# Inputs of the first eight heads packed in one array, one transfer a head or pair of heads, and new orders of work

## The edit

The host now packs, for each of the 128 partitions, one row: k of head 0, the 16 skip weights, the matrix of head 0, and then k and matrix of head 1, of head 2 and so on to head 7. The matrices of these heads are written out in full by the host. k of head 0 is one transfer and is issued first; skip weights and matrix of head 0 are the second; head 1 is the third; then heads 2 and 3, 4 and 5, 6 and 7 in one transfer each. The broadcast of the skip weights on ScalarE's queue goes, so tile 0 of `x` is first there. `x` is laid out by partition. Two waits of SyncE between its loads go. The call lists of SyncE, GpSimd, ScalarE, VectorE and TensorE have new orders; the operations, their shapes and their number on the engines stay as they were.

```diff
+K_COLS = HALVES * EXT * B
+HEAD_COLS = K_COLS + L
+def k_begin(n):
+    return n * HEAD_COLS + (H if n else 0)
+def matrix_begin(n):
+    return k_begin(n) + K_COLS + (0 if n else H)
...
+        heads_sb = sb("heads_sb", [P, H + DIRECT * HEAD_COLS])
+        k_ext = sb("k_ext", [P, H - DIRECT, K_COLS])
-        skip_all = sb("skip_all", [P, H])
...
+        def k_of(n, half):
+            if n < DIRECT:
+                return view(heads_sb[:, :], k_begin(n) + half * EXT * B, [[1, EXT * B]])
+            return k_ext[:, n - DIRECT, half * EXT * B:(half + 1) * EXT * B]
+        def toeplitz_of(n):
+            if n < DIRECT:
+                return heads_sb[:, matrix_begin(n):matrix_begin(n) + L]
+            return toeplitz[:, n - DIRECT, :]
...
 # SyncE
+            def load_heads(begin, end, done):
+                sp.dma_start(heads_sb[:, begin:end], heads[:, begin:end]).then_inc(done, 16)
-            load_direct(0, 1, direct_loaded[0])
-            load_k(0, 1, k_loaded[0])
-            load_k(1, 2, k_loaded[1])
-            load_direct(1, 2, direct_loaded[1])
+            load_heads(0, K_COLS, first_k_loaded)
+            load_heads(K_COLS, k_begin(1), heads_loaded[0])
+            load_heads(k_begin(1), k_begin(2), heads_loaded[1])
             load_x(1, 2, x_loaded[1])
-            load_k(2, 4, k_loaded[2])
-            load_direct(2, 4, direct_loaded[2])
+            load_heads(k_begin(2), k_begin(4), heads_loaded[2])
             load_x(2, 4, x_loaded[2])
-            load_k(4, 8, k_loaded[3])
-            sp.wait_ge(direct_loaded[1], 16)
-            load_direct(4, 6, direct_loaded[3])
-            load_direct(6, 8, direct_loaded[4])
-            sp.wait_ge(direct_loaded[2], 16)
-            load_k(8, 12, k_loaded[4])
+            load_heads(k_begin(4), k_begin(6), heads_loaded[3])
+            load_heads(k_begin(6), k_begin(8), heads_loaded[4])
+            load_k(8, 12, k_loaded[0])
             load_x(4, TILES, x_loaded[3])
...
 # GpSimd
-            pool.wait_ge(k_loaded[2], 16)
+            pool.wait_ge(heads_loaded[2], 16)
             pairs(2, 0, 1)
+            root_q(1)
             pairs(2, 1, 2)
-            root_q(1)
+            root_q(2)
             pairs(3, 0, 1)
             pairs(3, 1, 2)
-            pool.wait_ge(k_loaded[3], 16)
+            pool.wait_ge(heads_loaded[3], 16)
             pairs(4, 0, 2)
-            root_q(2)
             root_q(3)
...
 # ScalarE
-            act.dma_start(skip_all[:, :], skip.rearrange("h a -> (h a)").partition_broadcast(P)).then_inc(skip_loaded, 16)
-            act.dma_start(x_sb[:, 0, :], x[0:P, :]).then_inc(x_loaded[0], 16)
+            act.dma_start(x_sb[:, 0, :], x[:, 0, :]).then_inc(x_loaded[0], 16)
...
 # VectorE
-            dve.wait_ge(k_loaded[0], 16)
+            dve.wait_ge(first_k_loaded, 16)
             all_products(0, 0, 1)
-            dve.wait_ge(anti_ready, 1)
-            dve.wait_ge(skip_loaded, 16)
-            dve.wait_ge(direct_loaded[0], 16)
-            direct(0)
             all_products(0, 1, 2)
             dve.wait_ge(x_loaded[0], 16)
             stats_of_q(0)
             moments_of_q(0)
-            dve.wait_ge(k_loaded[1], 16)
+            variance_of_q(0)
+            dve.wait_ge(anti_ready, 1)
+            dve.wait_ge(heads_loaded[0], 16)
+            direct(0)
+            dve.wait_ge(heads_loaded[1], 16)
+            direct(1)
             all_products(1, 0, 1)
-            variance_of_q(0)
-            dve.wait_ge(direct_loaded[1], 16)
-            direct(1)
-            all_products(1, 1, 2)
             dve.wait_ge(x_loaded[1], 16)
             stats_of_q(1)
+            all_products(1, 1, 2)
             shift_of_q(0)
             moments_of_q(1)
-            dve.wait_ge(direct_loaded[2], 16)
+            variance_of_q(1)
+            dve.wait_ge(heads_loaded[2], 16)
             direct(2)
-            variance_of_q(1)
-            direct(3)
...
 # host
-    rows = np.asarray(x).reshape(B, TILES, TILE_HEADS, C, L).transpose(1, 3, 0, 2, 4).reshape(TILES * P, L)
+    rows = np.asarray(x).reshape(B, TILES, TILE_HEADS, C, L).transpose(3, 0, 2, 1, 4).reshape(P, TILES, L)
+    spread = taps[:DIRECT, 1 + np.arange(P)[:, None] + np.arange(L)[None, :]].transpose(1, 0, 2)
+    heads = np.concatenate([k[:, :DIRECT], spread], axis=2).reshape(P, DIRECT * HEAD_COLS)
+    heads = np.concatenate([heads[:, :K_COLS], np.broadcast_to(skips.reshape(1, H), (P, H)), heads[:, K_COLS:]], axis=1)
```

More of the change, by code:

```diff
@@ L71, in up_lanes, with build @@
     return slice(0, P) if t < FULL else slice(TAIL, P)
-def build(nc, x, ctx_ext, taps, skip, wg_t, s_gate, wu_t, s_up, wd_t, s_down, taps_pad, out):
+def build(nc, x, heads, ctx_ext, taps, skip, wg_t, s_gate, wu_t, s_up, wd_t, s_down, taps_pad, out):
     with ExitStack() as ctx:
@@ L300, in _ @@
         def _(sp):
-            def load_direct(first, last, done):
-                src = bass.AP(taps.tensor, first * (P + L) + 1, [[1, P], [P + L, last - first], [1, L]])
-                sp.dma_start(toeplitz[:, first:last, :], src).then_inc(done, 16)
+            def load_heads(begin, end, done):
+                sp.dma_start(heads_sb[:, begin:end], heads[:, begin:end]).then_inc(done, 16)
             def load_toeplitz(first, last, done):
                 src = bass.AP(taps_pad.tensor, first * (P + L) + 1, [[1, P], [P + L, last - first], [1, L]])
-                sp.dma_start(toeplitz[:, first:last, :], src).then_inc(done, 16)
+                sp.dma_start(toeplitz[:, first - DIRECT:last - DIRECT, :], src).then_inc(done, 16)
             def load_k(first, last, done):
-                sp.dma_start(k_ext[:, first:last], ctx_ext[:, first:last]).then_inc(done, 16)
+                first, last = first - DIRECT, last - DIRECT
+                sp.dma_start(k_ext[:, first:last, :], ctx_ext[:, first:last, :]).then_inc(done, 16)
             def load_x(first, last, done):
-                sp.dma_start(x_sb[:, first:last, :],
-                             x[first * P:last * P, :].rearrange("(t p) l -> p t l", p=P)).then_inc(done, 16)
+                sp.dma_start(x_sb[:, first:last, :], x[:, first:last, :]).then_inc(done, 16)
             def store(i, r):
@@ L373, in pairs @@
             def pairs(n, first, last):
-                k = k_ext[:, n, first:last, :]
+                k = k_of(n, first)
                 halves = last - first
@@ L398, in _ @@
             root_q(0)
-            pool.wait_ge(k_loaded[2], 16)
+            pool.wait_ge(heads_loaded[2], 16)
             pairs(2, 0, 1)
+            root_q(1)
             pairs(2, 1, 2)
-            root_q(1)
+            root_q(2)
             pairs(3, 0, 1)
             pairs(3, 1, 2)
-            pool.wait_ge(k_loaded[3], 16)
+            pool.wait_ge(heads_loaded[3], 16)
             pairs(4, 0, 2)
-            root_q(2)
             root_q(3)
             pairs(5, 0, 2)
+            pool.wait_ge(heads_loaded[4], 16)
             pairs(6, 0, 2)
             pairs(7, 0, 2)
-            pool.wait_ge(k_loaded[4], 16)
+            root_q(4)
+            pool.wait_ge(k_loaded[0], 16)
             pairs(8, 0, 2)
-            pairs(9, 0, 2)
             merge_front(nc.gpsimd, 2)
-            root_q(4)
             root_f(0)
             root_q(5)
+            root_f(1)
+            pairs(9, 0, 2)
             pairs(10, 0, 2)
-            root_f(1)
+            merge_front(nc.gpsimd, 3)
             pairs(11, 0, 2)
             root_q(6)
-            merge_front(nc.gpsimd, 3)
-            pool.wait_ge(k_loaded[5], 16)
+            pool.wait_ge(k_loaded[1], 16)
             pairs(12, 0, 2)
             root_f(2)
-            pairs(13, 0, 2)
             merge_front(nc.gpsimd, 4)
             low(0, 0)
+            root_q(7)
+            pairs(13, 0, 2)
             root_f(3)
-            root_q(7)
+            pairs(14, 0, 2)
             low(0, 1)
             low(0, 2)
-            pairs(14, 0, 2)
+            merge_front(nc.gpsimd, 5)
+            root_f(4)
             low(0, 3)
-            merge_front(nc.gpsimd, 5)
+            merge_front(nc.gpsimd, 6)
             low(0, 4)
-            root_f(4)
-            merge_front(nc.gpsimd, 6)
             pairs(15, 0, 2)
@@ L447, in _ @@
             root_f(6)
+            low(1, 4)
             add(0, 0)
-            low(1, 4)
             root_f(7)
-            add(0, 1)
             low(2, 0)
             low(2, 1)
+            add(0, 1)
+            low(2, 2)
             add(1, 0)
-            low(2, 2)
             add(1, 1)
@@ L538, in _ @@
             norm_q(0)
-            act.wait_ge(k_loaded[2], 16)
+            act.wait_ge(heads_loaded[2], 16)
             squares(2)
@@ L542, in _ @@
             squares(3)
-            norm_q(1)
-            act.wait_ge(k_loaded[3], 16)
+            act.wait_ge(heads_loaded[3], 16)
             squares(4)
             squares(5)
+            norm_q(1)
+            act.wait_ge(heads_loaded[4], 16)
             squares(6)
@@ L549, in _ @@
             evict_q(1)
```

(195 more changed lines are left out.)

26 lines of the change are left out of this document (12 added, 14 removed).

## The computation

```python
# first layer, q = layernorm(x), k = v = ctx_2048, D_HEAD = 8
kv = jnp.einsum('bhil,bhjl->bijhl', k_, v_)
y = irfft(rfft(kv, n=2 * L) * rfft(ssm_kernel, n=2 * L), n=2 * L)[..., :L]   # causal convolution
out = y + kv * D[None, None, None, :, None]
out = jnp.einsum('bijhl,bhil->bjhl', out, q_)
x = x + out
# second layer, on layernorm(x)
W = (wq - 128.0) * scale[:, None]
x = x + down(silu(gate(x)) * up(x))          # 256 -> 704 -> 256
```

## The kernel as it stood

| what | before |
|---|---|
| time, median of 2 runs | 78.59 us (78.29 to 78.88) |
| time of the profiled execution | 78.36 us |
| its span | 76.6 us |
| TensorE (PE) busy | 70.6 us, 92% |
| VectorE (DVE) busy | 64.2 us, 84% |
| GpSimd (POOL) busy | 54.9 us, 72% |
| ScalarE (ACT) busy | 46.7 us, 61% |
| matmuls of the feed-forward's gate and up, busy | 21.6 us |
| HBM read | 7.12 MB |
| mean granted TensorE clock | 0.998 |

### One profiled run, no edit

The page is one execution under the profiler, slowest core; times in us unless marked ns, Lnnn a source line. Parts: engine busy times, 40 slices in busy tenths (PEclk is TensorE's granted clock), DMA queues, the critical chain, the costliest instruction groups (busy, mean ns, idle before and its releaser), DMA issues.

```text
span 76.6 us, 1495 instructions
## 1 busy us (share of the span) xinstructions
PE 70.6 (92%) x469; PEld 56.6 (74%) x469; DVE 64.2 (84%) x191; ACT 46.7 (61%) x115; POOL 54.9 (72%) x73
## 2 busy tenths in 40 slices
PE   4979997999999999999999999999999999999920
PEld 3635535678788777787888797988897989899810
DVE  0058699999999999899999998999999993786760
ACT  0600467376769588976967468746767798765400
POOL 5003689699999899199899949459627899939230
PEclk9999999999999999999999999999999999999999
DMA  0597999999999100000000000000000222200404
GB/s 7 117 238 218 392 315 312 303 394 411 332 380 285 39 0 0 0 0 4 4 9 0 0 0 0 0 0 0 0 9 4 69 69 69 69 9 0 137 0 137
DMA packets 7304, 8.29 MB, mean 108 GB/s; under 512 B 992, under 2 KB 6400, under 8 KB 7296
## 3 DMA queue, kind: packets, MB, share of 16 engines
q1 hardware_dynamic: 6912, 8.00, 32.6%
q10 hardware_dynamic: 384, 0.19, 0.9%
HBM read 7.12 MB, written 1.07 MB: 107 GB/s over the span
## 4 chain that ended last, share of the span: by engine, by line
PE 63%; DVE 18%; DMA 7%; SPq 3%; ACT 2%; issue 2%; DVEq 0%; ACTq 0%
PE conv L1010 18%; PE conv L977 8%; PE turn L957 8%; PE down L1029 8%; PE conv L988 8%; PE conv L986 8%; DMA toeplitz<-taps 7%; DVE hidden L733 3%; DVE terms L718 3%; DVE terms L721 2%; PE turn L939 2%; PE turn L1029 2%; SPq L310 2%; DVE toeplitz L651 1%; ACT gate_act L508 1%
## 5 line engine op out<-in xcount | busy, mean ns | idle before, releaser
L1010 PE MATMUL conv<-f_parts,wgu 128*128 128x256 f16 x176 | 21.6, 273 | 0.3
L1010 PEld LDWEIGHTS conv<-f_parts,wgu 128*128 128x128 f16 x176 | 16.6, 98 | 3.6 <-DVE hidden L733 0.8
L376 POOL TENSOR_TENSOR products<-k_ext 128x512 f32<-128x512 f32 (+1 forms) x16 | 18.1, 1152 | 0.7 <-DMA k_ext<-ctx_ext 0.7
L508 ACT ACTIVATE gate_act<-conv,sg_sb 128x256 f32<-128x256 f32 (+1 forms) x24 | 11.2, 471 | 4.6 <-PE conv L1010 4.0
L733 DVE SCALAR_TENSOR_TENSOR hidden<-conv,su_sb,gate_act 128x256 f32<-128x256 f32 (+1 forms) x24 | 11.3, 478 | 3.0 <-ACT gate_act L508 2.7
L258 POOL TENSOR_TENSOR h_lo<-hidden,h_hi 128x256 fp32r<-128x256 f32 x18 | 12.9, 728 | 1.4 <-ACT h_hi L513 1.3
L977 PE MATMUL conv<-products,toeplitz 128*128 128x288 f32 x32 | 10.7, 417 | 0.9 <-DVE products L657 0.5
L718 DVE TENSOR_TENSOR terms<-conv,q_ext 128x512 f32<-128x512 f32 x16 | 10.8, 677 | 0.0
L986 PE MATMUL conv<-products,toeplitz 128*128 128x288 f32 x32 | 10.7, 415 | 0.1
L365 POOL TENSOR_TENSOR rstd_f<-variance_f,minus_half 128x1 f32<-128x1 f32 x8 | 5.4, 672 | 7.3 <-DVE variance_f L694 7.3
L988 PE MATMUL conv<-products,toeplitz 128*128 128x288 f32 x32 | 10.4, 406 | 0.0
(11 more groups left out here) (64 smaller groups left out, 120.2 us busy)
## 6 DMA issues: line engine op xcount, KB each, us to landing
k_ext<-ctx_ext SPq DMA_DIRECT2D x3, 384.0 KB, 6.3
toeplitz<-taps_pad SPq DMA_DIRECT2D x2, 512.0 KB, 7.1
out<-x_sb SPq DMA_DIRECT2D x8, 128.0 KB, 1.7
toeplitz<-taps SPq DMA_DIRECT2D x3, 256.0 KB, 4.6
wg_int<-wg_t SPq DMA_DIRECT2D x1, 704.0 KB, 7.5
wu_int<-wu_t SPq DMA_DIRECT2D x1, 704.0 KB, 8.7
wd_int<-wd_t SPq DMA_DIRECT2D x1, 640.0 KB, 8.8
x_sb<-x SPq DMA_DIRECT2D x1, 512.0 KB, 6.2
```

Of the source, the lines that this page charges most:

```text
L376: nc.gpsimd.tensor_tensor(view(products[:, n:n + 1], first * MADE + GROUP, [[MADE, halves], [GROUP, 4], [1, GROUP]]), view(k, 0, [[EXT * B ...
L508: nc.scalar.activation(gate_act[up_lanes(t), i % 2, t, :], gate_of(i, t), ACT.Silu, scale=sg_sb[gate_lanes(t), t:t + 1]).then_inc(gate_act ...
L1010: done = nc.tensor.matmul(bank_of(i, t)[:, n, :], wgu[:, c, column:column + P], f_parts[:, i % 2, part, c, :], start=(c == 0 and part == 0 ...
```

## On the chip

New time over old: 1.0202, so slower.

The changed kernel took 80.56 us (median of 11 executions, 79.57 to 81.54), the kernel before 78.82 us (median of 10, 77.97 to 79.08). The ratio is 1.0202, 95% interval 1.0151 to 1.0252, about 1.6 us. Medians are over all executions, and ratios leave out those that count as slow, so the two can differ a little. The profiled execution of the changed kernel took 80.87 us, its span is 79.1 us; the profiled kernel before took 78.36 us with a span of 76.6 us.

A forecast was written before the change was run, and what follows sets the result against it. With the engines full from about 12.4 us, only the transfer-gated first 12 us could win time: a dense phase 0.5 to 0.8 us earlier, new orders 0, so 78.6 less 0.7 is 77.9 us, 8 in 10 between 76.9 and 78.7.

The forecast's parts named there:

- k would come sooner: At the start: first k about 0.45 us sooner; for heads 2 and 3, k 0.3 us and matrix 0.6 us sooner.
- the dense phase: From about 12.4 us, where TensorE has no real gap: it would start 0.5 to 0.8 us earlier.
- the moved variance: On GpSimd ahead of head 3: variance put before the skip additions saves another 0.2 to 0.3 us.
- an earlier start would reach the end: Whole kernel: the earlier dense phase comes off the total time, 78.6 less 0.7 us.
- the new orders count as 0 give or take 0.5 us: Call lists after the start: their new orders add or save 0 us, give or take 0.5.
- The path to a loss that I named: GpSimd gets heads 2 and 3 later than 8.47 us, 448 KB landing whole; its full list carries the delay: 78.9 us.
- nothing could shrink or grow where the engines are full: After about 12.4 us: operations stay the same, so what follows the start can hardly shrink.

## Review

### Why the prediction was wrong

I forecast a gain of 0.7 us, to 77.9 us; the kernel lost about 1.6 us and took 80.56 us.

**That k would come sooner** was right in kind and too small. I took 0.45 us for the first k and 0.3 us for that of heads 2 and 3, and 0.6 us for their matrix. Measured were 1.05, 0.49 and 1.22 us. For the first k the issue came 0.43 us earlier, as I had it; the rest is its landing, 3.0 us after the issue for 3.6, a term that I had left out.

**That the dense phase, in which TensorE is always busy, would start 0.5 to 0.8 us earlier** holds for the transfers alone: with the old call lists TensorE began head 3 at 11.73 us and not at 12.42, 0.69 us earlier. In the changed kernel it began at 12.47 us. In all three traces that is 0.14 or 0.15 us after VectorE has multiplied head 0 by its q and so freed the buffer for head 3. In the changed kernel VectorE began that multiplication at 10.98 us, with the old lists at 10.24: its new list has the statistics of tile 3 and the skip addition of head 3 ahead of it. This is read from the traces; no run moved these calls alone, and TensorE was itself busy turning q of tile 1 until 12.34 us. I had counted the moved variance as a further saving for GpSimd. Tile 1's was, but tile 2's root was put in front of head 3 too and waited 0.85 us, so the first half of GpSimd's pairs for head 3 was ready at about 12.1 us, for 11.4 in the kernel before.

**That an earlier start would reach the end** failed even with the old lists, in a kernel that took 79.28 us for 78.58. ScalarE waited 0.94 us for k of heads 12 to 15, for which it had not waited before, and at head 8 the kernel was level again (25.59 us for 25.49). The likeliest reason is in the transfers, told here with the changed kernel's numbers: the list of loads no longer pauses, and the store of the padded filter copy took 6.3 us and not 3.8 to land. It landed at about 11.5 us for 11.0, and the weights are issued behind it, and that k behind the weights. The transfer engines moved 232 GB/s between 12 and 14 us, for 330 before. No run took the pauses by themselves, so this is argued. That issuing that k earlier ends the wait was shown, in the changed kernel: ScalarE no longer waited, and the time was 79.99 us for 80.56.

**That the new orders count as 0 give or take 0.5 us** is the step that decided the outcome. They cost two gaps on TensorE, 1.1 and 1.3 us in the profile, and these are the main cause of the loss that the runs show: the last matmul starts at 75.28 us with the new orders and at 73.11 us with the new transfers and the old orders. The timed medians give the orders less. They put the new transfers alone at 0.7 us over the kernel before (79.28 for 78.58) and the changed kernel at 1.7 us (80.56 for 78.82), so about 1 us is left for the orders; by the ratios it is 0.7 us. How the transfers cost that much in half of their executions stays open. The first gap, 1.1 us near 27 us in the profile, comes from one ScalarE call: the eviction of q of tile 3 stands behind the wait for k of heads 12 to 15 and behind 1.46 us of weight conversion. With that call alone moved back, the gap closed and the kernel took 80.09 us, a ratio to the kernel before of 1.0123 for the changed kernel's 1.0202: about 0.5 or 0.6 us, with intervals that overlap. The gap needs the new transfers too, as it also closed when that k was issued earlier and the call stayed where it was. The second, 1.3 us near 48 us, stayed in that kernel, which until then was level with the one before. There VectorE runs back merge, `low` and third merge in a row beside three GpSimd instructions that also read SBUF, and the two engines take turns. Put into the kernel before, with nothing else of the change, this order of three calls cost 1.9 us in the one execution at a full clock (80.74 for 78.87 us) and more in three others. That it makes such a gap is shown. That its removal from the changed kernel wins the rest is not: moving `low` alone left the ratio at 1.0251, with gaps of 0.45 and 0.82 us for the one of 1.3, and restoring all three calls together with the eviction gave 1.0303, as a merge then waited for ScalarE's wrap in its new place.

**The path to a loss that I named**, heads 2 and 3 later on GpSimd because 448 KB must land whole, did not happen: they came 0.49 us earlier. I took it that nothing could shrink or grow where the engines are full. It meant the reverse. With TensorE at 19.78 and VectorE at 19.45 of 20 us and every list in fixed order, a call that moves by one place has no slack to fall into.

### What to carry to other kernels

In a kernel whose engines are all nearly full, a faster start is worth only what the whole chain of later arrivals can follow: look up each later transfer, what its wait stands in front of in each list, and move evictions that another engine needs ahead of such waits. Keep VectorE instructions with two SBUF inputs apart from GpSimd's, above all where TensorE waits for the last of them. And a call list is one piece: VectorE's places for tile 5 from the new kernel cost 1.9 us in the old one, and the old ones cost about 1 us in the new one (81.06 us for 80.09).

### What the runs showed of the hardware

A short idle of TensorE can cost more than its length. In the kernel before with the three calls moved, TensorE stood for 1.54 us ahead of 48.14 us and for 1.41 us ahead of 50.21 us. It was busy 0.60 and 0.66 us of the two stretches from 46 and from 48 us, and then the granted clock fell, from its upper level of 2.4 GHz to its lower of 1.2 GHz:

```profile
46.00:48.00 2.00, 0.60 (x6) 0.40 (x4) 1.97 (x2) 0.82 (x2) 2.00 (x3) 1.00 0.00 0
48.00:50.00 2.00, 0.66 (x4) 0.42 (x4) 2.00 (x3) 0.00 (x0) 1.22 (x1) 0.76 0.00 0
50.00:52.00 2.00, 1.79 (x9) 1.35 (x10) 1.97 (x7) 1.32 (x3) 0.00 (x0) 0.50 0.00 0
52.00:54.00 2.00, 2.00 (x11) 1.72 (x11) 0.31 (x3) 0.86 (x2) 0.00 (x0) 0.50 0.00 0
54.00:56.00 2.00, 2.00 (x12) 1.79 (x10) 2.00 (x7) 0.78 (x2) 1.21 (x2) 0.53 0.00 0
56.00:58.00 2.00, 2.00 (x13) 1.59 (x12) 1.57 (x5) 0.91 (x2) 2.00 (x4) 1.00 0.00 0
```

Eight gate matmuls took 1.91 us at 53.2 us there, and 1.04 us at 48.6 us in the kernel before. The mean clock of that execution was 0.958, and it took 83.65 us, 2.9 us more than the one at 0.998. The gaps of the changed kernel, 1.1 and 1.3 us each, left the granted clock at 1.00.

A store of 24 KB from ScalarE's queue that was issued 2.1 us earlier (5.15 for 7.29 us) landed 0.4 us later than before. Beside it SyncE had issued its loads without a pause, k of heads 8 to 11 at 4.47 us and not at 9.15; that this is the reason was not tested.
